# Final normalization of an attention and expert kernel: one batch's statistics on ScalarE, two batches' outputs on VectorE, first result load in halves

## The diff under test

Batches 1 and 2 are scaled by DVE in place of ACT, before the second group's sums. Batch 5's two result rows are loaded in two halves of two columns each, and added half by half. Its mean and variance come from ACT: four Identity passes and four Square passes that accumulate a sum along the row, written into `out_sb` as scratch, with DVE turning the sums into mean and variance. POOL takes the inverse roots in the order of batches 6, 5, 7. Batch 6 is scaled by ACT, batches 5 and 7 half by ACT and half by DVE, and each is stored in two halves.

```diff
@@ -157,6 +157,10 @@
         rstd3 = sb("rstd3", [P, B, C])
         nb3 = sb("nb3", [P, B, C])
         out_sb = x_all
+        row_sum = sb("row_sum", [P, C])
+        square_sum = sb("square_sum", [P, C])
+        neg_mean = sb("neg_mean", [P, C])
+        H1, H2 = slice(0, C // 2), slice(C // 2, C)
         banks = [ctx.enter_context(nc.psum_tensor(f"bank{i}", [P, 512], F32)) for i in range(8)]
         pA, pB, pR, py = banks[0], banks[1], banks[2], banks[7]
@@ -215,6 +219,7 @@
         half_done, res3_done, st3_done, mv3_done = sem("half_done"), sem("res3_done"), sem("st3_done"), sem("mv3_done")
         ve3_done, rstd3_done, nb3_done, out_ready = sem("ve3_done"), sem("rstd3_done"), sem("nb3_done"), sem("out_ready")
         out_stored, half_ready = sem("out_stored"), sem("half_ready")
+        rest_loaded, row_sums, neg_mean_done = sem("rest_loaded"), sem("row_sums"), sem("neg_mean_done")
         block = ctx.enter_context(nc.Block())
         PERIODS = B + 3
@@ -340,16 +345,25 @@
             for b in range(LATE[0]):
                 store_out(b)
             results_landed(NT)
-            for b in GROUPS[1]:
+            sp.dma_start(y_in[0][:, FIRST, H1, :], ys_view[0, FIRST][:, H1, :]).then_inc(batch_loaded[FIRST], 16)
+            sp.dma_start(y_in[0][:, FIRST, H2, :], ys_view[0, FIRST][:, H2, :]).then_inc(rest_loaded, 16)
+            for b in range(FIRST + 1, B):
                 load_results(b)
-            for b in range(LATE[0], B - 1):
-                store_out(b)
-            H1, H2 = slice(0, C // 2), slice(C // 2, C)
-            sp.wait_ge(half_ready, C // 2)
-            sp.dma_start(out_view[B - 1][:, H2, :], out_sb[:, B - 1, H2, :]).then_inc(out_stored, 16)
-            sp.wait_ge(out_ready, C * (B - 1) + C // 2)
-            sp.dma_start(out_view[B - 1][:, H1, :], out_sb[:, B - 1, H1, :]).then_inc(out_stored, 16)
-            sp.wait_ge(out_stored, 16 * (B + 1))
+            for i, b in enumerate(LATE):
+                if i < 2:
+                    sp.wait_ge(half_ready, C * (i + 1))
+                else:
+                    sp.wait_ge(out_ready, C * (LATE[0] + i - 1))
+                sp.dma_start(out_view[b], out_sb[:, b, :, :]).then_inc(out_stored, 16)
+            made = C * (LATE[0] + 3)
+            sp.wait_ge(out_ready, made)
+            sp.dma_start(out_view[FIRST + 1], out_sb[:, FIRST + 1, :, :]).then_inc(out_stored, 16)
+            for n, b in enumerate((FIRST, B - 1)):
+                sp.wait_ge(out_ready, made + (n + 1) * C // 2)
+                sp.dma_start(out_view[b][:, H1, :], out_sb[:, b, H1, :]).then_inc(out_stored, 16)
+                sp.wait_ge(half_ready, 2 * C + (n + 1) * C // 2)
+                sp.dma_start(out_view[b][:, H2, :], out_sb[:, b, H2, :]).then_inc(out_stored, 16)
+            sp.wait_ge(out_stored, 16 * (B + 2))
         @block.gpsimd
@@ -440,8 +454,10 @@
                 b, step = last_step(j, -1)
                 if step == 3 and b not in LATE:
                     norm3(b)
-            for b in range(LATE[0], B):
+            for b in LATE:
                 norm3(b)
+            for n, b in enumerate((FIRST + 1, FIRST, FIRST + 2)):
+                inverse_root(rstd3[:, b, :], vareps3[:, b, :], ve3_done, FIRST + 1 + n, rstd3_done)
         @block.scalar
@@ -554,11 +570,31 @@
             ys_view = ys_dram.rearrange("(k b c p) d -> k b p c d", k=K, b=B, c=C)
             for i in range(YR):
                 act.wait_ge(y_stored[i], 16 * len(range(i, NT, YR)))
-            for b in GROUPS[1]:
+            act.dma_start(y_in[1][:, FIRST, H1, :], ys_view[1, FIRST][:, H1, :]).then_inc(batch_loaded[FIRST], 16)
+            act.dma_start(y_in[1][:, FIRST, H2, :], ys_view[1, FIRST][:, H2, :]).then_inc(rest_loaded, 16)
+            for b in range(FIRST + 1, B):
                 act.dma_start(y_in[1][:, b, :, :], ys_view[1, b]).then_inc(batch_loaded[b], 16)
-            for b in range(LATE[0], B):
-                for c in range(C if b < B - 1 else C // 2):
+            for b in LATE[2:]:
+                for c in range(C):
                     last_norm(b, c)
+            for c in range(C):
+                if c % 2 == 0:
+                    act.wait_ge(res3_done, FIRST + 1 + c // 2)
+                last = act.activation(out_sb[:, FIRST, c, :], base[:, FIRST * C + c, :], ACT.Identity,
+                                      accum_out=row_sum[:, c:c + 1])
+            last.then_inc(row_sums, 1)
+            act.wait_ge(neg_mean_done, 1)
+            for c in range(C):
+                last = act.activation(out_sb[:, FIRST, c, :], base[:, FIRST * C + c, :], ACT.Square,
+                                      bias=neg_mean[:, c:c + 1], accum_out=square_sum[:, c:c + 1])
+            last.then_inc(row_sums, 1)
+            for n, b in enumerate((FIRST + 1, FIRST, FIRST + 2)):
+                act.wait_ge(nb3_done, FIRST + 1 + n)
+                for c in range(C if b == FIRST + 1 else C // 2):
+                    act.activation(out_sb[:, b, c, :], base[:, b * C + c, :], ACT.Identity,
+                                   bias=nb3[:, b, c:c + 1], scale=rstd3[:, b, c:c + 1]).then_inc(out_ready, 1)
         @block.vector
@@ -892,35 +928,36 @@
                 dve.tensor_scalar(ysb[j % YR][:, :], r_y[j % 2][:, 0:D], xin[j % XR][:, WGT:WGT + 1], None, ALU.mult)\
                    .then_inc(ysb_done, 1)
-            def half_sum(b):
-                g = slice(b * C, (b + 1) * C)
+            def half_sum(b, n=None, columns=slice(0, C)):
+                g = slice(b * C + columns.start, b * C + columns.stop)
                 dve.wait_ge(batch_loaded[b], 16 + 16 * K)
                 dve.wait_ge(base_done, b + 1)
-                dve.tensor_tensor(base[:, g, :], base[:, g, :], y_in[0][:, b, :, :], ALU.add).then_inc(half_done, 1)
-            def whole_sum(b):
-                g = slice(b * C, (b + 1) * C)
-                dve.wait_ge(half_done, b + 1)
-                dve.tensor_tensor(base[:, g, :], base[:, g, :], y_in[1][:, b, :, :], ALU.add).then_inc(res3_done, 1)
-            def last_stats(b):
-                dve.wait_ge(res3_done, b + 1)
+                dve.tensor_tensor(base[:, g, :], base[:, g, :], y_in[0][:, b, columns, :], ALU.add).then_inc(half_done, 1)
+            def whole_sum(b, n=None, columns=slice(0, C)):
+                g = slice(b * C + columns.start, b * C + columns.stop)
+                dve.wait_ge(half_done, n or b + 1)
+                dve.tensor_tensor(base[:, g, :], base[:, g, :], y_in[1][:, b, columns, :], ALU.add).then_inc(res3_done, 1)
+            def last_stats(b, n=None):
+                dve.wait_ge(res3_done, n or b + 1)
                 for c in range(C):
                     last = dve.bn_stats(stats3[:, b, c, :], base[:, b * C + c, :])
                 last.then_inc(st3_done, 1)
-            def last_aggr(b):
-                dve.wait_ge(st3_done, b + 1)
+            def last_aggr(b, n=None):
+                dve.wait_ge(st3_done, n or b + 1)
                 for c in range(C):
                     last = dve.bn_aggr(mv3[:, b, c, :], stats3[:, b, c, :])
                 last.then_inc(mv3_done, 1)
-            def last_var(b):
-                dve.wait_ge(mv3_done, b + 1)
+            def last_var(b, n=None):
+                dve.wait_ge(mv3_done, n or b + 1)
                 dve.tensor_scalar(vareps3[:, b, :], mv3[:, b, :, 1], EPS, None, ALU.add).then_inc(ve3_done, 1)
-            def last_bias(b):
-                dve.wait_ge(rstd3_done, b + 1)
+            def last_bias(b, n=None):
+                dve.wait_ge(rstd3_done, n or b + 1)
                 dve.scalar_tensor_tensor(nb3[:, b, :], mv3[:, b, :, 0], -1.0, rstd3[:, b, :], ALU.mult, ALU.mult)\
                    .then_inc(nb3_done, 1)
@@ -950,18 +987,46 @@
                 if step == 3 and b not in LATE:
                     last_bias(b)
-            for b in LATE:
+            for i, b in enumerate(LATE):
                 last_bias(b)
-            for b in GROUPS[1]:
-                half_sum(b)
-                whole_sum(b)
-                last_stats(b)
-                if b > FIRST:
-                    last_bias(b - 1)
-                last_aggr(b)
-                last_var(b)
-            last_bias(B - 1)
+                if i < 2:
+                    for c in range(C):
+                        dve.tensor_scalar(out_sb[:, b, c, :], base[:, b * C + c, :], mv3[:, b, c, 0:1], rstd3[:, b, c:c + 1],
+                                          ALU.subtract, ALU.mult).then_inc(half_ready, 1)
+            F = FIRST
+            half_sum(F, columns=H1)
+            whole_sum(F, n=F + 1, columns=H1)
+            dve.wait_ge(rest_loaded, 16 * K)
+            half_sum(F, columns=H2)
+            whole_sum(F, n=F + 2, columns=H2)
+            half_sum(F + 1)
+            whole_sum(F + 1, n=F + 3)
+            last_stats(F + 1, n=F + 3)
+            dve.wait_ge(row_sums, 1)
```

(18 more changed lines are left out.)

## What the kernel has to compute

```python
def _layernorm(x, axis=-1, eps=1e-05):
    m = jnp.mean(x, axis=axis, keepdims=True)
    v = jnp.var(x, axis=axis, keepdims=True)
    return (x - m) / jnp.sqrt(v + eps)
...
    x = _layernorm(x + _L0_attn_ref(x, ...), axis=-1)
    x = _layernorm(x + _L0_ffn_ref(x, ...), axis=-1)   # routed + shared
```

## The kernel as it stood

| what | before |
|---|---|
| runs, us | 265.33 (median), 263.9 to 265.49 |
| profiled execution: own time, span, us | 265.33, 263.6 |
| granted TensorE clock, mean | 0.944 |
| busy: PE, DVE, ACT, POOL | 85%, 72%, 59%, 64% |
| last scatters issued by POOL, us | 239.86 to 240.84 |
| three SP and three ACT loads of results issued, us | 242.18 to 243.66 and 242.21 to 243.76 |
| six stores of whole batches (1 to 6) on SP, us | from 245.49 to 256.68 |
| two stores of half a batch (7), us | 256.98 and 257.40 |

### One profiled run, no edit

One profiled execution on the slowest core, in us unless ns is written; L12 is line 12 of the kernel. 1 busy time (PEld: TensorE's weight loads), 2 busy tenths in 40 slices (PEclk: granted clock), 3 DMA queues, 4 the chain that ended last, 5 costly groups with the idle time before them and its releaser, 6 DMA issues.

```text
span 263.6 us, 6148 instructions
## 1 busy us (share of the span) xinstructions
PE 223.9 (85%) x1490; PEld 193.3 (73%) x1490; DVE 188.5 (72%) x788; ACT 155.3 (59%) x363; POOL 168.7 (64%) x212
## 2 busy tenths in 40 slices
PE   7677879999999999898999999999999999990000
PEld 7455757897888887776999898999999999970000
DVE  3967689898889987776656656565656999970670
ACT  2235258778796875755666666666666667640950
POOL 3542227877878787876777766666765777668240
PEclk9999799999999999799999999999999999997555
DMA  6996102213121223374424332333326785110942
GB/s 188 330 392 142 40 0 93 73 52 92 41 92 52 82 92 113 90 189 103 118 81 108 100 96 83 94 80 89 89 52 187 209 231 139 51 36 7 296 137 80
DMA packets 42657, 30.41 MB, mean 115 GB/s; under 512 B 4824, under 2 KB 39262, under 8 KB 42624
## 3 DMA queue, kind: packets, MB, share of 16 engines
q1 hardware_dynamic: 36496, 20.77, 29.4%
q0 software_dynamic: 4544, 8.47, 9.8%
q10 hardware_dynamic: 1584, 0.79, 1.2%
HBM read 15.35 MB, written 13.47 MB: 109 GB/s over the span
## 4 chain that ended last, share of the span: by engine, by line
PE 48%; DVE 3%; DMA 2%; POOL 1%; issue 1%; ACT 1%; POOLq 0%; ACTq 0%; DVEq 0%
PE bank L1250 13%; PE bank L1155 7%; PE bank L1156 7%; PE bank L1157 7%; PE bank L1239 6%; PE bank L1134 3%; DMA rows<-ys_dram 2%; PE bank L1119 1%; PE bank L1125 1%; DMA ys_dram<-ysb,xin 1%; POOL ys_dram L437 1%; DVE stats L909 1%; ACT rows L476 1%; PE bank L1096 1%; DVE base L904 1%
## 5 line engine op out<-in xcount | busy, mean ns | idle before, releaser
L437 POOL DMA_INDIRECT ys_dram<-ysb,xin x78 | 76.7, 983 | 33.6 <-issue 27.8
L382 POOL DMA_INDIRECT xs_dram<-rows,pos x64 | 63.1, 987 | 22.3 <-issue 18.2
L886 DVE TENSOR_TENSOR hid_r<-bank,silu_r 128x256 f32<-128x256 f32 x78 | 32.9, 422 | 34.3 <-ACT silu_r L531 32.2
L1250 PEld LDWEIGHTS bank<-w_raw,hT 128*128 128x128 f32 x312 | 46.6, 190 | 7.1 <-issue 0.3
L1250 PE MATMUL bank<-w_raw,hT 128*128 x312 | 47.4, 274 | 0.0
L366 POOL TENSOR_TENSOR rstd<-vareps,neg_half 128x4 f32<-128x4 f32 x24 | 25.3, 1058 | 31.0 <-DVE vareps L583 14.8
L531 ACT ACTIVATE silu_r<-bank 128x256 f32<-128x256 f32 x78 | 29.9, 383 | 20.1 <-PE bank L1157 20.1
L1155 PE MATMUL bank<-w_hi,xt_hi 128*128 x78 | 37.5, 481 | 0.8 <-DVE xt_lo L776 0.8
L461 ACT ACTIVATE hT<-bank 128x256 f32<-128x256 f32 x78 | 30.0, 384 | 13.8 <-PE bank L1239 13.8
L1156 PE MATMUL bank<-w_hi,xt_lo 128*128 x78 | 31.0, 398 | 0.0
L1157 PE MATMUL bank<-w_lo,xt_hi 128*128 x78 | 30.7, 394 | 0.0
(11 more groups left out here) (157 smaller groups left out, 464.1 us busy)
## 6 DMA issues: line engine op xcount, KB each, us to landing
xin<-xs_dram SPq DMA_DIRECT2D x78, 65.0 KB, 2.4
w_raw<-experts_in SPq DMA_DIRECT2D x9, 384.0 KB, 7.1
rows<-ys_dram SPq DMA_DIRECT2D x13, 256.0 KB, 5.1
x_all<-x_in SPq DMA_DIRECT2D x8, 256.0 KB, 6.0
rows<-rows SPq DMA_DIRECT2D x8, 256.0 KB, 2.8
out<-x_all SPq DMA_DIRECT2D x7, 256.0 KB
ys_dram<-ysb,xin POOLq DMA_INDIRECT x78, 2.3
xs_dram<-pad_rows SPq DMA_DIRECT2D x16, 65.0 KB
```

The costliest lines, as they stand in the source:

```text
L382: pool.indirect_dma_start(xs_dram[group_of(a)][:, :], bass.IndirectOffsetOnAxis(pos[a % 2][:, c, k:k + 1], 0), rows[k][:, g, :], None).the ...
L437: pool.indirect_dma_start(ys_dram[:, :], bass.IndirectOffsetOnAxis(xin[j % XR][:, IDX:IDX + 1].bitcast(U32), 0), ysb[j % YR][:, :], None, ...
L886: dve.tensor_tensor(hid_r[j % 2][:, :], r_gu[j % 3][:, H:GU], silu_r[j % 2][:, :], ALU.mult).then_inc(rhid_done, 1)
L1250: last = pe.matmul(r_y[j % 2][:, 0:D], hT[j % 3][:, h * P:(h + 1) * P], wd, start=h == 0, stop=h == HH - 1)
```

## A guess before measuring

DVE bounds the kernel after PE ends; two waits were to eat the at most 0.9 us gained, leaving the last variance 0.2 us earlier. Likeliest was no measurable change: 265.1 us, range 263.8 to 266.6.

## On the chip

New time over old: 1.0058, so slower.

The kernel with the change takes 266.22 us (median of 20 runs, 264.22 to 267.72) against 265.04 us for the kernel before (median of 20 runs, 262.83 to 267.45). The ratio is 1.0058, with a 95% interval of 1.0037 to 1.0080: slower by 0.6%, about 1.5 us (0.0058 x 265.04). The ratio compares fast runs alone and leaves out two slow runs of the kernel before (267.17 and 267.45 us), so it is not the quotient of the two medians.

The account below looks back on a forecast made before the run.

Parts of the forecast that it names:

- the landing of batch 6's results: Tail, DVE: batch 6's loads, issued near 242.7, land 5.4 us later at 248.1, leaving DVE idle some 0.8 us.
- The second wait: Tail, DVE: ready for batch 5's variance at 252.7, it waits for ACT's Square passes until about 253.1.
- the statistics moved to ACT: DVE's row: batch 5's statistics and aggregation, 1.25 us, go; two small operations come; at most 0.9 us come back.
- Root, scaling and stores: After the last variance: POOL's root, the last scaling and the stores stay as they were.
- The scaling of batches 1 and 2 on DVE: Before the second group's sums: this work falls into DVE's idle time before the loads land.
- table load: ACT's Square: a 1.28 us load, with some 0.4 us on SP, gives 267.0 us; slower by over 1% had chance 0.07.

## Review

### Why the prediction was wrong

It forecast 265.1 us, no measurable change, with the last variance (the end of DVE's statistics of batch 7) 0.2 us earlier than before. The kernel became slower by 0.58% (0.37% to 0.80%; 266.22 us against 265.04), with the last variance 1.33 us later. All times below are counted from the issue of the first load of the second group, unless they stand as points of a timeline.

**The main cause.** The load of batch 5 in two halves delays the results of batch 6, which stand behind it on the same queues. DVE sums batch 5 sooner than before and then idles 3.64 us. Batch 6's sum begins at 8.27 us (7.19 before), the last variance comes at 14.31 (12.98 before), and the end of the span moves by the same 1.33 us. With batch 5's load whole again, and all the rest of the change in place, batch 6's sum began at 6.02 us, the last variance came at 12.06, and the kernel took 0.9987 of the time before (0.9955 to 1.0018). The cut loads alone, put into the kernel before, brought batch 6's sum to 8.18 us and the last variance to 13.97. So in the profiles the statistics on ACT and the rest of the change gain 12.98 - 12.06 = 0.92 us, and the cut loses 14.31 - 12.06 = 2.25.

**The step that failed: the landing of batch 6's results.** The prediction took batch 6's loads, issued near 242.7, to land 5.4 us later and DVE to idle 0.8 us for them. This wait decided, but it lasted 3.64 us. The 5.4 us were read from whole loads, and the prediction took the cut to leave the following loads alone. Counted from ACT's issue, the pair of batch 6's loads took 7.2 us to land, against 5.6 before and 5.5 with whole loads. It was also issued 0.5 us later than before, behind one load more on each queue (0.94 us after the first load in place of 0.43), which the prediction left out.

That 266.22 us still lies in the range it gave (263.8 to 266.6) is in part luck, as two misses ran against each other: batch 6's sum began 2.35 us later than forecast (8.27 in place of 248.1 - 242.18 = 5.92), and from there to the last variance it took 6.04 us in place of 6.9.

**The second wait did not come.** The prediction had ACT run four Identity passes that accumulate batch 5's sums until about 250.5 on the timeline of the kernel before (8.3 us after the first load's issue), and the Square passes until 253.1, 0.4 us after DVE needed them. The Identity passes ended by 248.06 on the timeline after (6.5 us): they began 0.8 us sooner than reckoned, at 246.80, and came 0.29 us apart in place of 0.58. DVE itself then came late: the Square passes started at 252.25, behind the mean, and ended at 253.90, before DVE ended batch 7's second sum at 254.09. With whole loads the same order held and the last variance came 0.92 us earlier than before, so ACT's part was a gain there.

**What held.** At most 0.9 us were to come back from the statistics moved to ACT. With whole loads 0.92 us did come back, 0.12 of it because DVE began batch 5's sums that much sooner (4.22 in place of 4.34), so about 0.8 us are the statistics'. Root, scaling and stores were to stay as they were: from the last variance to the end of the span it took 8.44 us before and after. The scaling of batches 1 and 2 on DVE did fall into idle time (done by 243.61, the first sum at 244.44), and Square called for no table load: there are sixteen loads, each 1283 ns, in the trace before and after, and ACT's passes in the tail stand without one.

**Rivals that fell.** The early stores of batches 1 and 2 looked like the cause, since they start 1.3 us earlier against the loads. Alone in the kernel before they moved the last variance by 0.05 us. With the cut, stores in flight add to the delay: held back until all loads had landed, in two kernels, they left batch 6 late (7.60 and 7.24 us, behind waits of 3.02 and 2.55), but the last variance came at 13.63 and 13.28, so 0.7 and 1.0 of the 2.25 us went with the stores and the rest stayed with the cut. These two kernels took 1.0018 and 1.0022 of the time before. How early the stores are does not show: with the cut alone, the first store at 3.79 us and not at 2.00, batch 6 was as late. Four loads on a queue in place of three are not the cause either: with batch 7 cut in place of batch 5, batch 6's sum began at 6.06 us.

**What stays open.** Why loads that follow the halves run slowly. The Trainium skill (DMA: Bandwidth & Descriptors, Why a DMA increments its semaphore by 16 and not by 1) states that the engines of one DMA finish independently and that only the full count of 16 means that all data has landed. The trace agrees: each load ends in 16 packets of 4 bytes, and with the cut their ends lie far apart. These are the times of those packets on ACT's queue, in us, with the two loads of batches 6 and 7 merged:

```
whole loads, batch 6:           245.99 to 246.45
whole loads, batch 7:           247.78 to 248.61
with the cut, halves of batch 5: 243.54 to 243.99 and 244.31 to 244.76
with the cut, batches 6 and 7:  246.24 246.32 246.53 246.62 246.77 247.21 247.32 247.66 ... 249.84 250.60 250.82 250.89
```

With whole loads the 16 ends of batch 6 on this queue lie within 0.46 us, and with the cut the first one comes sooner after the load's issue (246.24 - 242.57 = 3.67 us, against 245.99 - 241.58 = 4.41), but the others trail for microseconds, and a load counts as landed only with its slowest. The counts of the semaphore that both loads of batch 6 share show the same: with whole loads the 16th of 32 came 5.41 us after the first load's issue and the last at 6.00, with the cut the 16th at 5.69 and the last at 8.25. So half of the ends came nearly on time, and the others trailed. What sets them apart no run here shows.

By time the cause is shown by whole loads (0.9987) against the change (1.0058). The cut alone (1.0003, 0.9966 to 1.0040) and the cut of batch 7 (1.0022, 0.9991 to 1.0053) are told apart by the trace and not by their plain times. Each trace is one execution, for the first kernel the longest of its twelve runs (267.70 us) and for the second the shortest (262.92 us); 2.97 us of that distance lie ahead of the tail (243.56 against 240.59 for the first load's issue). At equal granted clock an estimate from their runs and those of the kernel before (a straight line of time on clock) puts the cut alone 0.5 us above the kernel before and the cut of batch 7 0.5 us under it, each within 0.3 us. By the same estimate whole loads are 0.55 us under the kernel before, the two kernels with held stores 0.43 and 0.09 above it, and the early stores alone 0.37 above it, so by time a small cost of the early stores is not excluded.

### What to carry to other kernels

A transfer that is cut to hand over its first piece sooner has to be judged by the landing of what stands behind it in the queue: batch 5's sum began 1.45 us earlier (4.34 to 2.89) and batch 6's 1.08 us later, and the later one set the end. Landing times read from whole loads hold for whole loads; if a small first piece is wanted, look at the following loads in a trace before counting on them. Where the head of a program varies by 3 us from one execution to the next, count a change in the tail from an event at the tail's start.

### What the runs showed of the hardware that was not expected

- With two loads of 128 KB ahead of two of 256 KB on each of two queues, the DMA engines moved 166 GB/s in the stretch from 3.5 to 5.0 us after the first issue, against 317 with three of 256 KB. No store is needed for it: 195 and 230 GB/s in two kernels with the stores held. With the cut alone in the kernel before it was 249. With the small loads last it does not appear: 309 GB/s in the same stretch.

```profile
244.09:245.59 1.50, 0.00 (x0) 0.00 (x0) 0.71 (x2) 1.50 (x5) 0.00 (x0) 0.50 1.15 309
```

- Stores of 512 KB issued 1.8 us earlier against the loads (1.52 us after the first load in place of 3.31) cost the last variance 0.05 us in a profile with whole loads; the time of that kernel, 1.0025 (0.9995 to 1.0055), does not exclude a cost.
- An Identity pass over 128x128 with an accumulator repeats every 0.29 us on ACT, its 0.19 us read of the accumulator lying across the end of one pass and the start of the next; a Square pass with a bias repeats every 0.39 us.
